# Linear attention: the values become the stationary operand in 32-column groups, and the dividing sums become a second product

## The chip, the cores and the metric

The kernel runs on one core of a Trainium2 chip. The metric is the device time of one execution in microseconds (us). The core has five engines that run their own instruction streams and meet at semaphores: TensorE (PE, matrix products; its weight loads are listed apart as PEld), VectorE (DVE), ScalarE (ACT), GpSimd (POOL) and SyncE (SP, which issues transfers). TensorE writes its products to PSUM banks of 128 partitions x 512 fp32 numbers, and VectorE and ScalarE read them from there.

## The reference

A small language model over 16 sequences of 256 tokens, width 256, fp32: embedding by four tables, softmax attention, a mixture of 8 experts (two for each token), a *linear attention*, and a second mixture of 8 experts (one for each token) with a layer norm. The change is in the linear attention, cut here to what matters:

```python
qf, kf = _compute_features(q), _compute_features(k)      # 64 positive features for each of 16 heads
kv_cum = cumsum(kf[:, :, None] * v[:, None, :])           # over the tokens up to t
k_cum  = cumsum(kf)
ctx    = einsum('bhtf,bhtfd->bhtd', qf, kv_cum)
den    = maximum(einsum('bhtf,bhtf->bht', qf, k_cum), 1e-6)
out    = (ctx / den[..., None]) @ w_out.T + b_out         # 16 heads of 16 columns side by side
```

For one head this is: scores = kf·qf over 64 features, those with a later key set to zero, ctx = scores · v, and den = the sum of a query's scores.

## The kernel before, in words

The linear attention takes two sequences at a time, a *pair* (8 pairs; the middle ones run in a hardware loop over two pairs). A pair has 16 *units*: 2 sequences x 8 groups of two heads. `pair(j, ...)` exists once for each engine, and each engine walks the same 16 steps u = 0..15. At step u TensorE does

- `products(u + 4)` (L1331): the features' projection of both heads, 128x128 by 512 columns, into one bank `F_BANK`; ScalarE takes exp and square of it (L1682, L1684) and VectorE clips and multiplies them (L1959, L1964, `features(u + 3)`);
- `scores(u + 2)` (L1343, L1344): for each of the two heads two products of 64 rows (head 0 sits on partitions 0 to 63, head 1 on 64 to 127), 256 and 128 columns. The three 128x128 blocks of a head are keys 0-127 by queries 0-127, keys 0-127 by queries 128-255, keys 128-255 by queries 128-255. VectorE multiplies them by the causal mask into `attn` (L1971, `mask(u)`), a ring of two;
- `values(u)` (L1358 to L1360): for each head and block a product with the *masked scores as the weights* (128x128, loaded anew each time) and the head's 16 values and a column of ones (`vone`, 17 columns) streaming. The out tile has queries on the partitions; column 17 is the sum that divides. The bank `AV_BANK` holds a quarter of the pair (4 units, a *part*).

After each 4 units `context` on VectorE (L1980, L1981, L1985) clips and inverts the 16 sums of each partition and divides, into `ctxv`. One pair later, at step 7, `turn_context` transposes it with 8 products (L362), ScalarE copies it (`copy_context`, L1728), at step 8 `project` multiplies by w_out (L1419), and `add_output` on VectorE (L2049) adds it to `c.h` at step 9. Around these, each engine's `pair` also holds the next pair's q, k and v (L1379, L1388, turned by L1403), the layer norms (`statistics`, `norm_scale`), and the router of the pair before (`choose`, `place`, L1433). The order on every engine is the order of the program, and everything is in the steps by hand: for TensorE the extra work stands at steps 1 and 3 (q and k), 4, 5 (v), 7, 8, 10, 12, 13, 14 and 15. The waits that tie the engines: `scores(u + 2)` needs `mask(u)` done and `features(u + 2)` done, `values(u)` needs `mask(u)`, `mask(u)` needs `values(u - 2)` done, `products(u + 1)` needs both ScalarE reads of `products(u)` done, and the first `values` of each part needs the bank read.

After pair 7 the second mixture of experts begins; its first flight is laced with the last pair's `turn_context`, `project` and router.

Of the kernel before, what the change touches and what calls it, by code (L numbers as in the profile page):

```python
# [31 lines left out]
P = 128  # L32
# [30 lines left out]
FRONT_STEPS, LINEAR_STEPS, POST_STEPS = 79, 172, 21  # L63
# [100 lines left out]
def setup(nc, ctx, c, a):  # L164
# [14 lines left out]
    def gpsimd(pool):  # L179
# [5 lines left out]
        pool.iota(c.iota8[:], [[1, EXP]], base=0, channel_multiplier=0,  # L185
                  allow_small_or_imprecise_dtypes=True).then_inc(consts, 1)
# [8 lines left out]
        pool.tensor_copy(c.causal[:, 1, :], c.ones[:]).then_inc(consts, 1)  # L195
# [4 lines left out]
        pool.wait_ge(consts, 12)  # L200
# [6 lines left out]
    def vector(dve):  # L207
# [21 lines left out]
        dve.wait_ge(consts, 12)  # L229

    return sync, gpsimd, tensor, vector

# [132 lines left out]
def front(nc, ctx, c, a):  # L366
# [63 lines left out]
    def sync(sp):  # L430
# [24 lines left out]
        for h in range(HEADS):  # L455
            r0 = HD * (h % 8)
            hh = h % 2
            sp.dma_start(c.omega[r0:r0 + HD, h // 2, hh * NF:(hh + 1) * NF].rearrange(
                "d (r m) -> d r m", r=2), a.omega[:, h].rearrange("r d m -> d r m")).then_inc(late_loaded, 16)
# [438 lines left out]
def middle(nc, ctx, c, a):  # L898
# [12 lines left out]
    V1 = HD + 1  # L911
# [17 lines left out]
    def view(area, at, k):  # L929
# [25 lines left out]
    ss, rn, rtmp = (sb(n, [P, 2 * NG]) for n in ("ss", "rn", "rtmp"))  # L955
# [3 lines left out]
    ctxT = [sb(f"ctxT{p}", [P, DC, T]) for p in two]  # L959
    x2T = [view(x_area, (12 * P, 2 * GT * D), DC), view(b2_area, None, DC)]  # L960
    lT = sb("lT", [EXP, PT * P])
# [20 lines left out]
    tiles_sum = sb("tiles_sum", [P, EXP, EXP])  # L982
# [19 lines left out]
    ctxv = [view(xT_area[q], None, PT) for q in two]  # L1002
    zT = [late_area[:, 6144:8192].rearrange("p (s k t) -> p s k t", s=2, k=DC),
          w2_area[1][:].rearrange("p (s k t) -> p s k t", s=2, k=DC)]
    vone = [sb(f"vone{q}", [P, 2, TT, HEADS, V1]) for q in two]
# [5 lines left out]
            for n in range(AT_RING)]  # L1011
    warm = sb("warm", [P, 1])
    den = sb("den", [P, TT, HEADS // 2])
    SEMS = ("copied weighted rows_summed h_summed length_known norm_known x_ready bout_added x_turned xT_ready qk_made qk_ready v_made v_ready "
            "sq_ready sq_read z_ready z_turned zT_ready "
            "ctx_turned ctxT_ready o_made o_added norm2_known x2_ready x2_turned x2T_ready lT_made lT_ready l_made "
            "logits_ready nbest_ready prob_ready took_ready r_made slots_ready kept rows_sent "
            "f_made ex_ready pr2_ready clipped feat_ready a_made a_masked av_made ctx_ready").split()
# [15 lines left out]
             "av_made": AT_RING, "ctx_ready": 1, "rows_sent": 1}  # L1034
# [25 lines left out]
    def zero_tails(engine):  # L1060

        engine.wait_ge(tails_known, 1)
        for e in range(EXP):
            r = engine.value_load(tail_i[0:1, e:e + 1], min_val=e * REGION, max_val=e * REGION + N)
            engine.dma_start(a.xg1[bass.ds(r, P), :], c.tail[:]).then_inc(tails, 16)
# [122 lines left out]
    def gpsimd(pool):  # L1188
# [73 lines left out]

        def store(u, q):
# [17 lines left out]
        unit_vectors(0)  # L1281
        store(LAST + 1, 1)
# [4 lines left out]
        add_bout(1)  # L1287
        pair(0, False, False, True, True, True)
# [32 lines left out]
    def tensor(pe, end_front):  # L1321
# [1094 lines left out]
```

## Time and profile before

| what | value |
|---|---|
| median of 3 runs | 1623.47 us (1618.77 to 1624.58) |
| the profiled execution's own time | 1614.3 us |
| its span in the profile | 1612.7 us |
| TensorE busy / weight loads / VectorE / ScalarE / GpSimd | 93% / 67% / 49% / 36% / 31% of the span |
| linear attention, first to last `values` | 805.6 to 1411.3 us |
| granted TensorE clock, mean | 0.960 of full speed |

### The profile page before, as it was taken

How to read it: one execution, taken by the hardware profiler on the slowest of the kernel's cores; microseconds unless marked ns; L12 is line 12 of the kernel's file. 1: busy time of each engine (PE TensorE's matmuls, PEld its weight loads, DVE VectorE, ACT ScalarE, POOL GpSimd, SP SyncE). 2: the span in 40 equal slices, each digit the busy share in tenths (PEclk: the TensorE clock that was granted, in tenths of full speed). 3: DMA queues.
4: the chain of work that ended last, by engine and by line, in shares of the span. 5: the costliest groups of instructions: out<-in, count | busy, mean ns of one | idle time of the engine just before them, and what ended most of it. 6: DMA issues, size and time to landing. Idle time of an engine off the chain costs nothing.

```text
span 1612.7 us, 24307 instructions
## 1 busy us (share of the span) xinstructions
PE 1494.6 (93%) x7290; PEld 1079.0 (67%) x7291; DVE 793.3 (49%) x2536; ACT 586.4 (36%) x1110; POOL 500.7 (31%) x527
## 2 busy tenths in 40 slices
PE   3798989899999999999889999999999999998995
PEld 2687878567666676666566677676667676766763
DVE  5266556610000000001467788786778786636443
ACT  0243434331221212214343454544353534345553
POOL 5556675230000000003344133241323020025665
PEclk9899999899999999999989999997999999989998
DMA  3500110432432424323011210101011012125331
GB/s 115 176 4 32 40 39 19 154 110 82 135 108 85 159 81 133 111 85 105 30 36 41 91 40 27 40 32 36 27 40 57 10 40 79 60 73 157 96 91 43
DMA packets 78507, 117.77 MB, mean 73 GB/s; under 512 B 13448, under 2 KB 61169, under 8 KB 77394
## 3 DMA queue, kind: packets, MB, share of 16 engines
q1 hardware_dynamic: 60930, 80.56, 15.9%
q0 software_dynamic: 17488, 36.10, 6.8%
q8 instruction: 45, 0.74, 0.2%
q14 instruction: 44, 0.36, 0.1%
HBM read 80.54 MB, written 41.07 MB: 75 GB/s over the span
## 4 chain that ended last, share of the span: by engine, by line
PE 75%; DVE 8%; issue 8%; POOL 4%; DMA 2%; ACT 2%; POOLq 0%; DVEq 0%; ACTq 0%; SPq 0%
PE banks L1528 14%; PE banks L1517 14%; PE banks L1331 6%; PE banks L1343 4%; PE banks L1605 4%; PE banks L1379 4%; PE banks L1619 4%; PE banks L1358 4%; PE banks L1360 3%; PE banks L1359 3%; POOL lin_w_area L469 3%; PE banks L518 2%; PE banks L362 2%; PE banks L1388 2%; PE banks L1419 2%
## 5 line engine op out<-in xcount | busy, mean ns | idle before, releaser
L1528 PE MATMUL banks<-lin_w_area,all_big 128*128 128x256 f32 x1024 | 225.7, 381 | 2.4 <-ACT all_big L1806 0.7
L1517 PE MATMUL banks<-lin_xT_area,lin_w_area 128*128 128x512 f32 x512 | 225.2, 596 | 2.4 <-ACT lin_xT_area L1815 1.4
L1528 PEld LDWEIGHTS banks<-lin_w_area,all_big 128*128 128x128 f32 x1024 | 193.2, 190 | 32.6 <-issue 5.5
L1806 ACT ACTIVATE all_big<-banks,all_b1T 128x512 f32<-128x512 f32 x128 | 87.7, 687 | 319.7 <-PE banks L1517 319.6
L1682 ACT ACTIVATE lin_w_area<-banks,all_f_shift,all_f_scale 128x512 f32<-128x512 f32 x128 | 99.4, 777 | 269.8 <-PE banks L1331 269.8
L1517 PEld LDWEIGHTS banks<-lin_xT_area,lin_w_area 128*128 128x128 f32 x512 | 97.4, 191 | 118.4 <-issue 93.7
L469 POOL DMA_INDIRECT lin_w_area<-in_L_tok_emb_dram,lin_late_area x128 | 129.1, 1008 | 71.4 <-issue 43.7
L1971 DVE TENSOR_TENSOR lin_x_area<-banks,all_causal 128x768 f32<-128x768 f32 x128 | 122.0, 953 | 19.6 <-PE banks L1360 9.0
L1265 POOL DMA_DIRECT2D out_moe<-lin_y_area x16 | 12.3, 769 | 366.2 <-issue 366.2
L2209 DVE TENSOR_TENSOR lin_y_area<-banks,lin_b_area 128x256 f32<-128x256 f32 x64 | 27.2, 424 | 194.5 <-PE banks L1528 194.5
L1343 PEld LDWEIGHTS banks<-lin_w_area 64*128 64x128 f32 x512 | 41.8, 193 | 120.0 <-issue 97.7
L1964 DVE SCALAR_TENSOR_TENSOR lin_w_area<-lin_w_area,all_f_weight 128x512 f32<-128x512 f32 x128 | 115.8, 905 | 6.2
L1343 PE MATMUL banks<-lin_w_area 64*128 64x256 f32 x512 | 95.0, 445 | 17.1 <-DVE lin_x_area L1971 16.8
L2205 DVE COPY lin_xT_area<-banks 128x512 f32<-128x512 f32 x15 | 10.4, 691 | 202.9 <-PE banks L1506 202.9
L1358 PE MATMUL banks<-lin_vone,lin_x_area 128*128 128x17 f32 x512 | 101.1, 273 | 0.0
L1360 PE MATMUL banks<-lin_vone,lin_x_area 128*128 128x17 f32 x512 | 99.0, 269 | 0.0
L1359 PE MATMUL banks<-lin_vone,lin_x_area 128*128 128x17 f32 x512 | 98.3, 268 | 0.0
L1358 PEld LDWEIGHTS banks<-lin_vone,lin_x_area 128*128 128x128 f32 x512 | 79.6, 196 | 15.3 <-issue 1.6
L480 POOL DMA_INDIRECT rows_moe<-lin_late_area x64 | 62.9, 983 | 77.6 <-DVE lin_late_area L355 58.1
L1360 PEld LDWEIGHTS banks<-lin_vone,lin_x_area 128*128 128x128 f32 x512 | 81.0, 200 | 0.0
L1359 PEld LDWEIGHTS banks<-lin_vone,lin_x_area 128*128 128x128 f32 x512 | 80.4, 198 | 0.0
L1331 PE MATMUL banks<-lin_late_area,all_omega 128*128 128x512 f32 x128 | 73.1, 655 | 6.0 <-ACT lin_w_area L1684 4.1
(317 smaller groups left out, 2652.1 us busy)
## 6 DMA issues: line engine op xcount, KB each, us to landing
lin_w_area<-in_L_ffn_W_dram SPq DMA_DIRECT2D x32, 1024.0 KB, 8.0
rows_moe<-lin_w_area SPq DMA_DIRECT2D x8, 1024.0 KB, 10.8
lin_x_area<-rows_moe SPq DMA_DIRECT2D x16, 512.0 KB, 9.7
out_moe<-lin_y_area POOLq DMA_DIRECT2D x16, 512.0 KB, 8.9
lin_xn<-rows_moe SPq DMA_DIRECT2D x39, 128.0 KB, 2.1
all_big<-in_L_ffn_expert_w_dram SPq DMA_DIRECT2D x8, 512.0 KB, 7.7
lin_y_area<-all_h SPq DMA_DIRECT2D x8, 512.0 KB
lin_late_area<-in_L_ffn_expert_w_dram SPq DMA_DIRECT2D x8, 512.0 KB, 5.6
```

Of the source, the lines that this page charges most:

```text
L469: pool.indirect_dma_start(c.cat[:, n, EMB_AT[i]:EMB_AT[i] + EMB_D[i]], None, a.emb[i], bass.IndirectOffsetOnAxis(ap=row_now[:, i, n:n + 1] ...
L1331: pe.matmul(F_BANK, c.omega[:, g, :], zT[parity(q, u)][:, p, g // HALF, :], start=True, stop=True).then_inc(s["f_made"], 1)
L1343: pe.matmul(out[:, 0:T], f[r, T:T + P], f[r, 0:T], start=True, stop=True)
L1358: pe.matmul(out[0], at[:, hh, 0, :], v[:, p, 0, head, :], start=True, stop=True)
L1359: pe.matmul(out[1], at[:, hh, 1, :], v[:, p, 0, head, :], start=True, stop=False)
L1360: ins = pe.matmul(out[1], at[:, hh, 2, :], v[:, p, 1, head, :], start=False, stop=True)
L1517: ins = pe.matmul(H_BANKS[n % 2], W1[q][:, k, n * P:(n + 1) * P], mxT[q][:, k, :], start=k == 0, stop=k == DC - 1)
L1528: ins = pe.matmul(Y_BANKS[t % 2][:, 0:D], hT[q][:, k, t * P:(t + 1) * P], W2[q][:, k, :], start=k == 0, stop=k == HC - 1)
L1682: act.activation(ex[u % RING][:], F_BANK, ACT.Exp, scale=c.f_scale[:], bias=c.f_shift[:])\
L1806: act.activation(hT[q][:, n, :], H_BANKS[n % 2], ACT.Gelu, bias=c.b1T[:, bass.ds(e * HC + n, 1)])\
L1964: dve.scalar_tensor_tensor(feat[u % RING][:], ex[u % RING][:], c.f_weight[:], pr2[u % RING][:], ALU.mult, ALU.mult).then_inc(s["feat_ready ...
L1971: dve.tensor_tensor(attn[u % AT_RING][:].rearrange("p h b t -> p h (b t)"), a_banks(u)[:, :, 0:3 * P], c.causal[:].rearrange("p b t -> p ( ...
```

## The change

`values` changes its operands' roles. The weights are now 32 columns of `vz`, which holds for each two heads [16 values, 16 zeros, 16 values]; the columns are taken so that the head's values fall in the first or second half of the 32, and the other half gets zeros. The masked scores stream: first blocks 0 and 1 together (256 columns), then block 2 (128 columns). The two heads of a unit write to two of the four 32-partition quarters of `AV_BANK` (columns 0:256), and heads of even and odd `g` add up in the same quarter. A second product of the same streams with weights taken from a strip of zeros and ones (`strip`; of the 32 columns taken SLOT = 4 are ones, at a place that tells the group of heads) gives the dividing sums, in the other two quarters, columns 256:512. The result now has the heads' columns on the partitions and the tokens along the columns, which is what `project` wants.

Which heads sit in a unit changes with it (`unit_head`), by another placement of omega. After a part, ScalarE copies the values (`copy_values`, 128x256) and VectorE adds the sums (`add_dens`, 128x256) to `den`, one after the other, and then the bank is free. With the last part VectorE clips and inverts all sums of the pair (`rden`, 128x256). One pair later, at step 6, `spread_dens` brings them with four 128x128 by 256 products with a 0/1 matrix `sel` to the layout of the values, at step 8 VectorE multiplies (`divide`, two of 128x512), and `project` follows. `turn_context`, `copy_context` and `context` are gone. On VectorE, `features(u + 3)` now stands ahead of the part's work. Room is made by sharing constants, and the tails of the rows in DRAM are copied from DRAM.

```diff
         def values(j, q, u):
             p, g = u // GP, u % GP
             pe.wait_ge(s["a_masked"], made(j, u, "a_masked"))
             if u % HALF == 0:
-                pe.wait_ge(s["ctx_ready"], j * (UNITS // HALF) + u // HALF + 1)
-            at, v = attn[u % AT_RING], vone[q]
-            for hh in two:
-                head = 2 * g + hh
-                k = head % HEADS % (2 * HALF)
-                out = [AV_BANK[:, (t * 2 * HALF + k) * V1:(t * 2 * HALF + k + 1) * V1] for t in two]
-                pe.matmul(out[0], at[:, hh, 0, :], v[:, p, 0, head, :], start=True, stop=True)
-                pe.matmul(out[1], at[:, hh, 1, :], v[:, p, 0, head, :], start=True, stop=False)
-                ins = pe.matmul(out[1], at[:, hh, 2, :], v[:, p, 1, head, :], start=False, stop=True)
+                pe.wait_ge(s["av_read"], j * PARTS + u // HALF + 1)
+            at, v = attn[u % AT_RING], vz[q]
+            kind = g % 2
+            slot = (2 * p + g // HALF) * 2 + kind
+            ones_at = QUAD - SLOT * (slot + 1)
+            for t, cols in ((0, (0, T)), (1, (P, T))):
+                begin, end = kind == 0 and t == 0, kind == 1 and t == TT - 1
+                for hh in two:
+                    head = unit_head(g, hh)
+                    at_row = head % 8 // 2 * QUAD
+                    v_at = head // 2 * 3 * HD + kind * HD
+                    pe.matmul(AV_BANK[at_row:at_row + QUAD, cols[0]:cols[1]], v[:, p, t, v_at:v_at + QUAD],
+                              at[:, hh, 2 * t:2 + t, :], start=begin, stop=end)
+                for hh in two:
+                    at_row = (unit_head(g, hh) % 8 // 2 + 2) % 4 * QUAD
+                    ins = pe.matmul(AV_BANK[at_row:at_row + QUAD, T + cols[0]:T + cols[1]],
+                                    strip[:, ones_at:ones_at + QUAD], at[:, hh, 2 * t:2 + t, :], start=begin, stop=end)
             ins.then_inc(s["av_made"], 1)
...
-        def turn_context(j, q):
-            pe.wait_ge(s["ctx_ready"], j * (UNITS // HALF) + UNITS // HALF + AHEAD["ctx_ready"])
+        def spread_dens(j):
+            pe.wait_ge(s["den_known"], j + 1)
             for p in two:
-                turn_tiles(pe, c, E[p], ctxv[q][:, p * TT:(p + 1) * TT], DC).then_inc(s["ctx_turned"], 1)
+                for k in range(DC):
+                    ins = pe.matmul(E[p][:, k * T:(k + 1) * T], sel[:, 2 * p + k, :], rden[:], start=True, stop=True)
+                ins.then_inc(s["den_spread"], 1)
...
+        def copy_values(j, q, part):
+            act.wait_ge(s["av_made"], made(j, part * HALF + HALF - 1, "av_made"))
+            act.activation(ctxT[q][part // 2][:, part % 2, :], AV_BANK[:, 0:T], ACT.Copy).then_inc(s["av_kept"], 1)
...
+        def add_dens(j, part):
+            dve.wait_ge(s["av_kept"], j * PARTS + part + 1)
+            made_now = AV_BANK[:, T:2 * T]
+            if part == 0:
+                if not first(j):
+                    dve.wait_ge(s["den_known"], j)
+                dve.tensor_copy(den[:], made_now).then_inc(s["av_read"], 1)
+                return
+            dve.wait_ge(s["av_read"], j * PARTS + part + AHEAD["av_read"])
+            dve.tensor_tensor(den[:], den[:], made_now, ALU.add).then_inc(s["av_read"], 1)
+            if part == PARTS - 1:
+                dve.wait_ge(s["av_read"], (j + 1) * PARTS + AHEAD["av_read"])
+                if not first(j):
+                    dve.wait_ge(s["den_spread"], turn(j - 1, 1))
+                step.run(dve.tensor_scalar(den[:], den[:], 1e-6, None, ALU.max))
+                dve.reciprocal(rden[:], den[:]).then_inc(s["den_known"], 1)
+
+        def divide(j, q):
+            for p in two:
+                dve.wait_ge(s["den_spread"], turn(j, p))
+                flat = ctxT[q][p].rearrange("p k t -> p (k t)")
+                dve.tensor_tensor(flat, flat, E[p][:], ALU.mult).then_inc(s["ctxT_ready"], 1)
...
@@ vector: def pair
-                if u == 0 and (finish or not first(j)):
-                    context(j - 1, 1 - q, UNITS // HALF - 1)
-                if u and u % HALF == 0:
-                    context(j, q, u // HALF - 1)
                 if u + 3 < UNITS or prepare:
                     features(j, u + 3)
+                if u == 0 and (finish or not first(j)):
+                    add_dens(j - 1, PARTS - 1)
+                if u and u % HALF == 0:
+                    add_dens(j, u // HALF - 1)
+                if finish and u == 8:
+                    divide(j - 1, 1 - q)
```

## Rows read from the trace of the kernel before

**Rows 1.** The page: span, then busy us (share of the span) and instructions of each engine

```profile
span 1612.7 us, 24307 instructions
PE 1494.6 (93%) x7290; PEld 1079.0 (67%) x7291; DVE 793.3 (49%) x2536; ACT 586.4 (36%) x1110; POOL 500.7 (31%) x527
```

**Rows 2.** Windows: length, then PE, PEld, DVE, ACT, POOL busy, clock, DMA, GB/s

```profile
1200.74:1245.11 44.37, 44.37 (x260) 31.53 (x259) 36.93 (x86) 19.28 (x40) 12.38 (x10) 1.00 0.13 48
1245.11:1266.84 21.73, 20.55 (x136) 15.19 (x135) 19.60 (x61) 10.80 (x19) 0.98 (x1) 0.92 0.08 25
1266.84:1276.44 9.60, 9.60 (x66) 6.54 (x65) 5.04 (x10) 6.28 (x13) 2.35 (x1) 1.00 0.00 1
```

**Rows 3.** Timeline of TensorE, one step of pair 5: start us, us, engine, line

```profile
1245.11 1.02 PE L1331 MATMUL banks<-lin_w_area,all_omega 128*128 128x512 f32 x2
1246.06 0.71 PE L1343 MATMUL banks<-lin_w_area 64*128 64x256 f32 x4
...
1246.92 0.40 PE L1358 MATMUL banks<-lin_vone,lin_x_area 128*128 128x17 f32 x2
...
1248.28 0.68 PE L1331 MATMUL banks<-lin_w_area,all_omega 128*128 128x512 f32 x1
```

**Rows 4.** Timeline of TensorE in the tail: eight transposes, and one `project`

```profile
1423.33 1.04 PE L362 MATMUL banks<-all_ident,lin_xT_area 128*128 128x128 f32 x8
...
1425.51 3.62 PE L1419 MATMUL banks<-all_woutT,lin_ctxT 128*128 128x256 f32 x16
```

**Rows 5.** Weight loads by form, 800 to 1412 us: busy us, mean ns, idle before

```profile
L1360 PEld LDWEIGHTS banks<-lin_vone,lin_x_area 128*128 128x128 f32 x512 | 81.0, 200 | 0.0
...
L1433 PEld LDWEIGHTS banks<-lin_b_area,all_gateT 128*8 128x8 f32 x28 | 2.5, 90 | 3.5
```

**Rows 6.** Timeline of a run of eight 512-column products, and a load within it

```profile
1043.96 3.68 PE L1379 MATMUL banks<-all_wqkvT,lin_turned_area 128*128 128x512 f32 x8
...
1044.47 0.19 PEld L1379 LDWEIGHTS banks<-all_wqkvT,lin_turned_area 128*128 128x128 f32 x1 [0.24 <-issue]
```

**Rows 7.** Groups by form over pair 5: VectorE work near the new work in kind

```profile
L1985 DVE TENSOR_TENSOR lin_xT_area<-banks,lin_den 128x256 f32<-128x256 f32 x5 | 2.1, 424 | 0.2
L2021 DVE TENSOR_TENSOR lin_vone<-banks,all_bqkv 128x512 f32<-128x512 f32 x2 | 1.4, 692 | 1.1 <-PE banks L1388 1.0
L1981 DVE RECIPROCAL lin_den<-lin_den 128x16 f32<-128x16 f32 x4 | 1.0, 253 | 0.1
...
L2067 DVE RECIPROCAL lin_psum_p<-lin_psum_p 128x4 f32<-128x4 f32 x1 | 0.2, 169 | 0.0
```

**Rows 8.** Timeline of VectorE, steps 8 and 9 of pair 5

```profile
1237.11 0.96 DVE L1971 TENSOR_TENSOR lin_x_area<-banks,all_causal 128x768 f32<-128x768 f32 x1 [0.19 <-DVE lin_rn L116]
...
1239.26 0.75 DVE L1964 SCALAR_TENSOR_TENSOR lin_w_area<-lin_w_area,all_f_weight 128x512 f32<-128x512 f32 x1
...
1242.14 0.96 DVE L1971 TENSOR_TENSOR lin_x_area<-banks,all_causal 128x768 f32<-128x768 f32 x1 [0.30 <-DVE lin_rn L116]
...
1244.33 2.30 DVE L1964 SCALAR_TENSOR_TENSOR lin_w_area<-lin_w_area,all_f_weight 128x512 f32<-128x512 f32 x1
```

**Rows 9.** Timeline of GpSimd at that time

```profile
1242.09 4.00 POOL L1222 TENSOR_TENSOR lin_late_area<-lin_late_area,lin_rn 128x1024 f32<-128x1024 f32 x2 [7.84 <-DVEq L2040]
```

**Rows 10.** Timeline of VectorE at step 12: the part's work, then the next features

```profile
1257.76 0.16 DVE L1980 TENSOR_SCALAR lin_den<-banks 128x16 f32<-128x16 f32 x1
...
1258.59 0.42 DVE L1959 TENSOR_SCALAR lin_w_area<-lin_w_area 128x512 f32<-128x512 f32 x1
```

**Rows 11.** Timeline of TensorE at step 12

```profile
1257.99 0.71 PE L1343 MATMUL banks<-lin_w_area 64*128 64x256 f32 x4 [1.01 <-DVE lin_x_area L1971]
```

**Rows 12.** Timeline of three engines at the border of pairs 5 and 6

```profile
1275.72 0.17 DVE L1980 TENSOR_SCALAR lin_den<-banks 128x16 f32<-128x16 f32 x1 [4.42 <-PE banks L1360]
...
1276.20 1.08 ACT L1701 ACTIVATE lin_turned_area<-banks 128x512 f32<-128x512 f32 x2 [1.73 <-PE banks L362]
...
1280.65 0.71 PE L1343 MATMUL banks<-lin_w_area 64*128 64x256 f32 x4
```

More of the change, by code:

```diff
@@ L954, in middle, with lT_of @@
     NG = TT * 2 * HEADS
-    ss, rn, rtmp = (sb(n, [P, 2 * NG]) for n in ("ss", "rn", "rtmp"))
+    ss, rn = (sb(n, [P, 2 * NG]) for n in ("ss", "rn"))
     norm = PairNorm(sb, "norm")
     shift = sb("shift", [P, PT])
-    ctxT = [sb(f"ctxT{p}", [P, DC, T]) for p in two]
+    apart = carve(xT_area[0])
+    sel, den, strip, rtmp, tiles_sum = (apart(k) for k in ([P, 4, P], [P, T], [P, 2 * QUAD - SLOT], [P, 2 * NG], [P, EXP, EXP]))
+    odd = carve(xT_area[1])
+    ctxT = [[sb(f"ctxT{p}", [P, DC, T]) for p in two], [odd([P, DC, T]) for p in two]]
     x2T = [view(x_area, (12 * P, 2 * GT * D), DC), view(b2_area, None, DC)]
-    lT = sb("lT", [EXP, PT * P])
+    rden = sb("rden", [P, T])
+    def lT_of(j):
+        last = isinstance(j, int) and j == PAIRS - 1
+        return xT_area[0][0:EXP, 0:PT * P] if last else turned_area[0:EXP, PT * P:2 * PT * P]
     rows_out = view(y_area, None, PT)
@@ L1261, in pair, with build_sel @@
                 add_bout(j + 2)
+        def build_sel():
+            pool.memset(sel[:], 0.0).then_inc(s["sel_zeroed"], 1)
+            wait_apart(pool, c.passed, s["sel_zeroed"], 1)
+            for k in range(4):
+                for half in two:
+                    at = sel[:, k, half * 2 * QUAD:(half + 1) * 2 * QUAD].rearrange("p (c t i) -> p c t i", c=2, t=2)
+                    pool.affine_select(out=at, in_=at, compare_op=ALU.not_equal, fill=1.0,
+                                       base=(half - 1) * 2 * QUAD - 2 * SLOT * k, channel_multiplier=1,
+                                       pattern=[[-QUAD, 2], [-SLOT, 2], [0, HD]]).then_inc(s["sel_built"], 1)
         def store(u, q):
@@ L1475, in pair @@
                     make_v(j + 1)
-                if finish and u + early == 7:
+                if finish and u == 6:
                     if prepare:
@@ L1480, in pair @@
                         pe.wait_ge(s["slots_ready"], j - 1)
-                    turn_context(j - 1, 1 - q)
-                if finish and u + early == 8:
-                    project(j - 1)
+                    if not place:
+                        pe.wait_ge(s["sel_built"], 8)
+                    spread_dens(j - 1)
+                if finish and u == 8:
+                    project(j - 1, 1 - q)
                 if prepare and u == (11 if opening else 10):
@@ L1644, in tensor @@
         pe.wait_ge(s["slots_ready"], PAIRS - 1)
-        turn_context(PAIRS - 1, 1)
+        spread_dens(PAIRS - 1)
         turn_hidden(0)
-        project(PAIRS - 1)
+        project(PAIRS - 1, 1)
         downs(0, e)
@@ L1766, in pair @@
             for u in range(UNITS):
+                if u == 0 and (finish or not opening):
+                    copy_values(j - 1, 1 - q, PARTS - 1)
+                if u and u % HALF == 0:
+                    if place and u == HALF:
+                        act.wait_ge(s["o_made"], turn(j - 2, 1))
+                    copy_values(j, q, u // HALF - 1)
                 if u + LEAD < UNITS or prepare:
@@ L1780, in pair @@
                     squares(j + 1, u - 8 if opening else u // 4)
-                if finish and u + early == 8:
-                    copy_context(j - 1)
                 if finish and u + early == 12:
@@ L2193, in pair @@
                     statistics(j + 2, norm)
-                if finish and u + early == 9:
+                if finish and u == 9:
                     add_output(j - 1)
@@ L2261, in vector @@
         pair(PAIRS - 1, 1, True, True, False, False)
-        context(PAIRS - 1, 1, UNITS // HALF - 1)
+        add_dens(PAIRS - 1, PARTS - 1)
         place(PAIRS - 2)
+        divide(PAIRS - 1, 1)
         add_output(PAIRS - 1)
```

90 lines of the change are left out of this document (45 added, 45 removed).

## The prediction

> **What bounds the kernel now.** The page comes first: TensorE is busy for 93% of the span, VectorE for 49% [rows 1]. That share is a mean over stages, so the second view is the busy time by window, set to one middle pair (pair 5, 75.7 us, the three windows together) [rows 2]. In the first and the last window TensorE has no gap at all: 44.37 of 44.37 and 9.60 of 9.60 us. In the middle one, steps 9 to 13, it has gaps (20.55 of 21.73), the clock falls to 0.92, and VectorE is busy for 19.60 of 21.73 us. The third view is the timeline, which says who is late there: at step 12 `scores` waited 1.01 us for the causal mask of VectorE [rows 11]. So some three quarters of a pair are bound by TensorE and one quarter by VectorE's queue. A faster `values` is worth its full price in the first kind and nothing in the second. One more row counts: at step 9 a feature product takes 2.30 us where the one before took 0.75, and GpSimd works from 1242.09 on [rows 8, 9]. VectorE's late steps begin there.
>
> **The change on TensorE.** `values` of one unit runs from 1246.92 to 1248.28, 1.36 us, for twelve matmul records of 17 columns [rows 3]: 0.113 us from start to start, with a 128-column weight load for each. After the change there are sixteen records: four streams of 256 columns twice over, and four of 128 twice over. What they cost hangs on whether the four column groups stream together. The trace has no product in any column group but the first. The nearest row is `scores`: two streams of 256 and two of 128, each twice, in two *row* groups. A 256-column record costs 3.62/16 = 0.226 us when in a row [rows 4], so one after another `scores` would take 4 x 0.226 + 4 x 0.113 = 1.36 us. It takes 1246.06 to 1246.92 = 0.86 us [rows 3], so the row groups do run together: 2 x 0.226 + 2 x 0.113 = 0.68, and 0.18 for the first load and for letting the array run empty. Bounds for the new `values`: all four groups together, 0.86 us; two at a time, 2 x 0.68 + 0.18 = 1.54 us; one after another, 4 x 0.68 = 2.7 us. I take 0.86, since `scores` is the nearest row, a group of the array's columns being as separate as one of its rows. Saved: 0.50 us a unit; lost in the worst case: 1.35 us a unit.
>
> The Trainium skill speaks both for and against this. "TensorE: Matmul & The Clock Gate", Part 3, gives a measured speedup of 2.38 for three column groups; by that figure four groups would come to roughly 2.7/3 = 0.9 us, an estimate, close to the value taken. The same part says that a weight load overlaps a matmul in flight only where the row group differs. All four column groups use all rows, so by that rule no load of the new `values` would be hidden. What this case shows of it is the next paragraph.
>
> A load of 128 columns starts at 1044.47, inside a run of eight 512-column products that use all rows themselves, and the run keeps its pace: 3.68 us for eight [rows 6]. So loads are hidden there, with the same rows on both sides; whether they are across column groups no row shows. Bare, sixteen loads would cost between four times 0.09 us (a load of 8 columns, the four groups side by side) and sixteen times 0.09 [rows 5]: `values` at 1.2 to 2.3 us. This is a rival below.
>
> `turn_context` goes (eight transposes, 1.04 us, 0.9 from start to start) and `spread_dens` comes: four products of 256 columns, eight records, 8 x 0.226 = 1.8 us [rows 4]. Net +0.9 us a pair, in a step where TensorE has no gap.
>
> **On VectorE and ScalarE.** `context` took 1257.76 to 1258.59 = 0.83 us a part [rows 10], 3.3 a pair. New: four `add_dens` of 128x256 from PSUM at 0.42, the clip of 128x256 at no more than that, 0.3 taken, `divide` twice 0.69 [rows 7], and the reciprocal of 128x256. The latter is the unknown: 4 numbers a partition take 0.169 us, 16 take 0.253, so 0.007 us for each number [rows 7]: 0.25 + 240 x 0.007 = 1.9 us. If the step were mostly start-up it would be 0.42 like L1985. I take 1.9. Sum 1.7 + 0.3 + 1.9 + 1.4 = 5.3, so +2.0 us a pair. ScalarE loses two copies of 128x512 (1.08 as two in a row [rows 12]) and gains four of half the size, some 0.4 each; it is idle for half of each window [rows 2], so that is free but at the border below.
>
> **Where it lands in a pair of 75.7 us.**
>
> *Steps 14, 15 and 0 to 5* (TensorE without a gap): eight units save 8 x 0.50 = 4.0 us. At the border some comes back. The last part's values end near 1275.6. `context` then took 1275.72 to about 1276.6. Now ScalarE's copy stands in its queue behind two copies that end at 1277.3 [rows 12]; then 0.4 for it, 0.4 for `add_dens`, 0.3 and 1.9 for clip and reciprocal, and only then the mask of step 1 (0.95): done at 1281.2 and some signalling. TensorE wants it for `scores` at step 1, at 1280.65 before [rows 12] and 0.50 sooner after the change. A wait of about 1.2 us. So -2.8.
>
> *Steps 6 to 8*: three units save 1.5, `spread_dens` costs 0.9. But `project` now waits for `divide`, which stands on VectorE behind the mask of step 8 (ends 1238.07 [rows 8]), features (1.3), `add_dens` (0.4) and 1.4 for itself: 1241.2, against 1240.9 for TensorE. And VectorE's step 9 starts 1.0 us later than 1242.14 (+0.4 +1.4 -0.8).
>
> *Steps 9 to 13* (VectorE's queue): the savings of TensorE do nothing but for the last 0.5 of step 13. The stretch starts 1.0 later and gets 0.4 back at step 12. Steps 6 to 13 together: about +0.1.
>
> Sum: -2.7 us a pair. The clock takes some of that: the middle window already fell to 0.92 [rows 2], when TensorE had gaps, and it now gets 2 us more of them. Half of a further stretch at half clock for each pair, like that of the middle window (0.08 x 21.73 = 1.7 us), is an estimate of 0.9. So -1.8 for each of the six pairs that both prepare and finish (1 to 6): -10.8. Pair 0 waits for GpSimd's sums at step 5 and has no finish, and pair 7 waits for its chain of norm and router; I give them -2 each. The tail gets `spread_dens` for the transposes, +0.9. Total -10.8 - 4 + 0.9 = -13.9 us. Against the profiled execution that is 1614.3 - 13.9 = 1600.4 us, with a span of 1612.7 - 13.9 = 1598.8; it lies 9.2 us under the median of 1623.47, so by the median 1609.6, rounded to 1610 (-0.8%). The constants that share room, the strip, and the tails' copy from DRAM cost nothing: GpSimd is 31% busy and these lie before the stage or in transfers that later flights wait for; uncovered, they would be under 2 us.
>
> About 0.5% (8 us) is what a measurement of this kernel can tell from no change.
>
> **The rivals.**
>
> 1. *The column groups take turns.* For it: no row shows a second column group. Against it: the row groups run together. `values` is 2.7 us, +1.35 a unit, +21.6 + 0.9 a pair, less the 3 us that TensorE waited in steps 9 to 13: +19 x 8 = +155 us, 1778 us. It decides from a `values` above 1.4 us on. Chance 0.12; this is the rival on the slower side.
>
> 2. *Loads lie bare, or groups run two by two.* `values` 1.2 to 1.6 us: -0.1 to +0.2 a unit, and with `spread_dens`, the border and VectorE's 2 us each pair is 1 to 3 us longer: +6 to +22, 1630 to 1645 us. Chance 0.14. The rule on loads of the skill's clock-gate page would lead here; the load inside the run of full-width products [rows 6] speaks against it.
>
> 3. *The part's new chain binds.* `values` at 0.86, but the first one of each part waits for ScalarE's copy and then for an `add_dens` that stands behind the features: at step 12 and 8 the mask's end + 1.3 + 0.4, where `scores` end 1.0 after it; with the reciprocal, 3 to 4 us a pair, all that was won: 1620 to 1628 us. The rows for it are the wait at step 12 [rows 11] and VectorE's 19.60 of 21.73 [rows 2]. Chance 0.08.
>
> The forecast has 0.66. Its own range is 1593 (no new stall at the border, reciprocal 0.4, no further clock loss) to 1628.
>
> **Range and chances.** 1592 to 1636 leaves out rival 1 (0.12), the dear half of rival 2 (0.05) and a little below (0.03). Faster by over 0.5%: two thirds of the forecast's chance and a bit of rival 3, 0.47. Slower: rival 1, over half of rival 2, a little of the rest, 0.23. Same: 0.30.
>
> **What would show it.** In the profile after: matmul records of 32 weight columns that start in fours within some tens of ns, and a step without extra work near 2.7 us where it was 3.17; if a step is 4.5 us, rival 1. VectorE's reciprocal of 128x256 near 1.9 us. Waits of `scores` for the mask at step 1 and still at steps 11 to 13; waits of `values` for `add_dens` longer than 1 us at each part would mean rival 3. The pair's length near 74 us. Wrong by most would be the 0.86, which no row of a column group backs, and then the clock, of which I only extend what one window shows.

## The result: 1580.4 us against 1624.0, and the profile after

The changed kernel took 1580.37 us (median of 4 runs, 1577.62 to 1583.50), the one before 1624.03 beside it (4 runs, 1618.77 to 1629.87): a ratio of 0.9731, with a 95% interval from 0.9692 to 0.9770. Measured again on another chip it was 1579.89 against 1617.84, ratio 0.9768 (0.9744 to 0.9792). So the change is worth 38 to 44 us. The forecast was 13.9 us, and the result lies below its range.

The page after begins with the two lines that answer to [rows 1]. TensorE is busy for 84.6 us less, VectorE for 22 us more:

```profile
span 1576.0 us, 25356 instructions
PE 1410.0 (89%) x7802; PEld 951.0 (60%) x7803; DVE 815.5 (52%) x2504; ACT 588.5 (37%) x1126; POOL 502.2 (32%) x536
```

The timeline of TensorE, a step of pair 5 without a wait, answers to [rows 3]:

```profile
1205.00 1.02 PE L1365 MATMUL banks<-lin_w_area,all_omega 128*128 128x512 f32 x2
1205.95 0.71 PE L1377 MATMUL banks<-lin_w_area 64*128 64x256 f32 x4
...
1206.81 0.41 PE L1400 MATMUL banks<-lin_x_area,lin_vz 128*32 128x256 f32 x2
1206.83 0.41 PE L1404 MATMUL banks<-lin_x_area,lin_xT_area 128*32 128x256 f32 x2
1207.05 0.39 PE L1400 MATMUL banks<-lin_x_area,lin_vz 128*32 128x256 f32 x2
...
1207.27 0.28 PE L1400 MATMUL banks<-lin_x_area,lin_vz 128*32 128x128 f32 x2
...
1207.60 0.70 PE L1457 MATMUL banks<-lin_rden,lin_xT_area 128*128 128x256 f32 x2
```

The two heads' products (L1400) and the two products for the sums (L1404) start 0.02 us apart, the second pass 0.24 us later. The four products of a pass run side by side, each in its own column group. `values` takes 1206.81 to 1207.60 = 0.79 us where it took 1.36, and the step without extra work 2.60 where it took 3.17: 0.57 us saved, against 0.50 forecast.

The windows of pair 5, cut at the same steps as [rows 2] (steps 0 to 8, 9 to 13, 14 and 15), and then the stage from 790 to 1370 us:

```profile
1174.51:1218.25 43.74, 40.62 (x296) 24.06 (x295) 38.18 (x83) 19.21 (x41) 10.87 (x9) 1.00 0.14 49
1218.25:1239.83 21.58, 16.35 (x155) 9.90 (x155) 19.58 (x56) 11.03 (x20) 2.48 (x2) 1.00 0.08 25
1239.83:1248.93 9.10, 8.37 (x74) 4.77 (x73) 6.63 (x13) 6.29 (x13) 2.47 (x1) 1.00 0.00 0
790.00:1370.00 580.00, 509.98 (x3998) 299.51 (x3996) 482.05 (x1088) 276.95 (x531) 170.46 (x151) 0.97 0.15 48
```

This pair got only 1.3 us shorter (74.4 against 75.7), and TensorE now has gaps in all three stretches, 65.3 of 74.4 us busy. Steps 9 to 13 took 21.58 us against 21.73, as VectorE's queue had it. The forecast had 1.8 us for such a pair, so here the change is worth *less* than forecast, and yet the whole is worth about three times the forecast. The clock of this pair was 1.00 but for the 0.92 of the middle window before. The rest of the gain has to lie in other pairs.

Three stretches show where. Each runs from the second `values` of a pair to the second of the next, in pair 0 (there from the very first), pair 4 and pair 6; first the kernel before, then the changed one:

```profile
805.60:892.46 86.86, 79.26 (x441) 56.29 (x439) 59.87 (x125) 38.10 (x70) 37.93 (x31) 0.88 0.19 59
1119.05:1202.56 83.51, 81.96 (x459) 58.52 (x457) 61.12 (x153) 35.84 (x70) 24.58 (x21) 0.89 0.11 32
1278.26:1352.76 74.50, 73.58 (x450) 52.37 (x448) 55.08 (x133) 30.25 (x58) 8.61 (x8) 0.98 0.19 65
```

```profile
803.43:881.37 77.94, 64.42 (x509) 36.77 (x507) 59.45 (x118) 40.03 (x76) 40.42 (x40) 0.93 0.21 68
1102.41:1176.36 73.95, 66.81 (x522) 39.64 (x520) 62.19 (x148) 36.63 (x74) 24.68 (x21) 0.98 0.13 37
1250.79:1320.10 69.31, 64.12 (x515) 37.70 (x513) 57.82 (x131) 30.59 (x60) 8.61 (x8) 1.00 0.20 70
```

These three got 8.9, 9.6 and 5.2 us shorter, 23.7 of the 32.5 us that the whole run from the first to the last `values` got shorter (602.9 to 570.4). In pairs 0 and 4 the kernel before ran at 0.88 and 0.89 of full clock, the changed one at 0.93 and 0.98. In the third the clocks are nearly the same, 0.98 and 1.00; there VectorE is busy for 58 us where the stretches of pairs 1 to 5 after the change have 61 to 65, and more of TensorE's saving is kept.

VectorE's new pieces and the wait at the border of pairs 5 and 6, by time; they answer to [rows 12]:

```profile
1249.70 0.39 ACT L1777 ACTIVATE lin_xT_area<-banks 128x256 f32<-128x256 f32 x1
...
1250.13 0.42 DVE L2038 TENSOR_TENSOR lin_xT_area<-lin_xT_area,banks 128x256 f32<-128x256 f32 x1 [1.86 <-ACT lin_xT_area L1777]
...
1250.58 0.29 DVE L2043 TENSOR_SCALAR lin_xT_area<-lin_xT_area 128x256 f32<-128x256 f32 x1
...
1250.91 1.75 DVE L2044 RECIPROCAL lin_rden<-lin_xT_area 128x256 f32<-128x256 f32 x1
...
1252.58 0.90 DVE L2023 TENSOR_TENSOR lin_x_area<-banks,all_causal 128x768 f32<-128x768 f32 x1
...
1253.62 0.71 PE L1377 MATMUL banks<-lin_w_area 64*128 64x256 f32 x4 [0.92 <-DVE lin_x_area L2023]
```

The copy 0.39, the add 0.42, the clip 0.29, the reciprocal 1.75 and then the mask, and TensorE waits 0.92 us: as worked out (0.4, 0.4, 0.3, 1.9, 1.2).

Who waits for whom from 790 to 1375 us has the new main wait of TensorE, `scores` for the mask. It was 16.8 us in 17 waits in the same stage before; [rows 11] is one of those.

```profile
PE banks L1377 <- DVE lin_x_area L2023: 51.3, 43, 5.7
```

### The profile page after: what moved, and what is told of

Same layout as the page of the kernel before. It is cut to its first block, busy times and chain, and to the rows that moved or that the text cites. A ratio compares the mean times of both kernels' runs of the same rounds, so it can differ in the third digit from the quotient of the medians.

```text
span 1576.0 us, 25356 instructions
## 1 busy us (share of the span) xinstructions
PE 1410.0 (89%) x7802; PEld 951.0 (60%) x7803; DVE 815.5 (52%) x2504; ACT 588.5 (37%) x1126; POOL 502.2 (32%) x536
## 4 chain that ended last, share of the span: by engine, by line
PE 62%; DVE 14%; issue 12%; POOL 6%; ACT 3%; DMA 2%; DVEq 0%; POOLq 0%; ACTq 0%; SPq 0%
PE banks L1566 14%; PE banks L1577 14%; POOL lin_w_area L481 5%; PE banks L1654 4%; PE banks L1365 4%; PE banks L1668 4%; PE banks L1424 4%; PE banks L1400 3%; PE banks L1377 3%; DVE lin_x_area L2023 2%; PE banks L530 2%; DVE lin_w_area L2011 2%; PE banks L1433 2%; DMA lin_w_area<-in_L_tok_emb_dram,lin_late_area 1%; PE banks L588 1%
## 5 line engine op out<-in xcount | busy, mean ns | idle before, releaser
L1377 PE MATMUL banks<-lin_w_area 64*128 64x256 f32 x512 | 92.6, 433 | 51.3 <-DVE lin_x_area L2023 51.3
L1377 PEld LDWEIGHTS banks<-lin_w_area 64*128 64x128 f32 x512 | 41.2, 187 | 151.0 <-issue 123.6
L1400 PE MATMUL banks<-lin_x_area,lin_vz 128*32 128x256 f32 (+1 forms) x1024 | 112.2, 341 | 6.7 <-DVE lin_xT_area L2038 4.4
L1404 PE MATMUL banks<-lin_x_area,lin_xT_area 128*32 128x256 f32 (+1 forms) x1024 | 112.1, 342 | 0.0
L2011 DVE TENSOR_SCALAR lin_w_area<-lin_w_area 128x512 f32<-128x512 f32 x128 | 73.4, 574 | 29.0 <-ACT lin_w_area L1731 28.6
L1400 PEld LDWEIGHTS banks<-lin_x_area,lin_vz 128*32 128x32 f32 x1024 | 50.5, 111 | 45.2 <-issue 11.9
L1733 ACT ACTIVATE lin_w_area<-banks 128x512 f32<-128x512 f32 x128 | 75.2, 588 | 0.0
L1668 PE MATMUL banks<-lin_late_area,lin_w_area 128*128 x312 | 72.9, 383 | 2.2 <-ACT lin_w_area L1927 2.1
```

Of the source, the lines that this page charges most:

```text
L1377: pe.matmul(out[:, 0:T], f[r, T:T + P], f[r, 0:T], start=True, stop=True)
L1400: pe.matmul(AV_BANK[at_row:at_row + QUAD, cols[0]:cols[1]], v[:, p, t, v_at:v_at + QUAD], at[:, hh, 2 * t:2 + t, :], start=begin, stop=end)
L1404: ins = pe.matmul(AV_BANK[at_row:at_row + QUAD, T + cols[0]:T + cols[1]], strip[:, ones_at:ones_at + QUAD], at[:, hh, 2 * t:2 + t, :], sta ...
L1668: ins = pe.matmul(y_bank[q][:, 0:D], hidT[q][:, k, :], W2r[:, bass.ds(e[q] * HC1 + k, 1), :], start=k == 0, stop=k == HC1 - 1)
L2011: dve.tensor_scalar(ex[u % RING][:], ex[u % RING][:], EXP_LO, EXP_HI, ALU.max, ALU.min)\
```

## The experiments

Two theories. *A: TensorE's time.* The saving on TensorE is kept in more steps than the forecast thought, and the cost on VectorE is smaller. *B: the clock.* The kernel before ran this stage in part at half clock, and with the new `values` the clock falls for less of the time; the forecast had this term with the wrong sign (+5.4 us).

**The kernel before, twelve more times** (no edit), for its clock run by run.

> The kernel before, unchanged, for its clock run by run. Theory A (the gain beyond the forecast is TensorE time): its runs differ little in granted clock, 0.003 at most, and the times do not follow it; the change's 44 us then have to be found in the steps. Theory B (a good part is clock: the changed kernel meets fewer stretches at half clock): the granted clock varies by 0.01 or more from run to run and lies below the changed kernel's 0.971 to 0.973, and each 0.01 of it goes with 8 to 16 us.

Its median was 1616.37 us, from 1613.23 to 1634.38, and the other runs of the kernel before on that chip went from 1606.27 to 1631.05. The granted clock, a mean over the span, went from 0.940 to 0.967, its median 0.956; a line through these 35 runs gives 9.4 us for each 0.01 (correlation -0.82). The changed kernel had 0.964 to 0.973, median 0.972. 0.016 at that slope is 15 us. That is an estimate, and a rough one: the mean over the span also takes in stretches outside the linear attention. One of 20.5 us at half clock, from 19.4 us on, stands in the profile of these runs (the one of 1634.4 us) and not in the first of 1614.3 us. It lowers the mean by 0.006 and moves the first `values` by 1.2 us only. The stage from 790 to 1370 us in the two profiled executions of the kernel before, first the one of 1614.3 us, then one of 1634.4:

```profile
790.00:1370.00 580.00, 557.00 (x3308) 395.64 (x3307) 438.13 (x1055) 263.48 (x496) 166.17 (x138) 0.95 0.14 44
```

```profile
790.00:1370.00 580.00, 558.61 (x3200) 397.39 (x3198) 426.06 (x1008) 256.46 (x478) 167.18 (x138) 0.92 0.14 44
```

TensorE is busy for 96% in both, and the clock is at 0.95 and 0.92: at its lower level (1.2 instead of 2.4 GHz) for a tenth and a sixth of the stage. After the change it is 0.97 with TensorE busy for 88%. So more idle time did not mean a lower clock. That is theory B's pattern, but not yet a cause.

Gaps have their part all the same. In the trace of the kernel before, each of the ten falls of the clock between 800 and 1400 us comes with 0.4 to 2.8 us of TensorE's idle time in the 5 us before it (a length chosen for this count), and only 13% of all the moments in that stage have as much behind them. For the nine falls after the change it is 1.7 to 3.8 us.

**Only the width of the streams** in the kernel before: 128 columns through each product of `values` in place of 17. The outputs of neighbouring heads overlap, so the result is not kept; the count of products, the weight loads and all other work stay.

```diff
+            wide = v[:].rearrange("p s t h e -> p s t (h e)")
...
-                out = [AV_BANK[:, (t * 2 * HALF + k) * V1:(t * 2 * HALF + k + 1) * V1] for t in two]
-                pe.matmul(out[0], at[:, hh, 0, :], v[:, p, 0, head, :], start=True, stop=True)
...
+                lo = head * 9
+                out = [AV_BANK[:, (t * 2 * HALF + k) * V1:(t * 2 * HALF + k) * V1 + P] for t in two]
+                pe.matmul(out[0], at[:, hh, 0, :], wide[:, p, 0, lo:lo + P], start=True, stop=True)
...
```

> The kernel before with 128 columns streaming through each of the values' products in place of 17 (the numbers are wrong; the weight loads, the count of products and everything else stay). A weight load's pace of 0.11 us has room for 128 columns at full clock, so TensorE's time hardly grows. Theory B (the values' 17-column streams are what lets the clock fall; the changed kernel streams all the time): the granted clock rises from about 0.956 to 0.97 or more and the time falls by 8 to 16 us. Theory A (clock is not touched by what streams): clock 0.956 and no gain, or up to 5 us slower for the wider streams.

1594.94 us (1592.53 to 1596.11) against 1616.48; ratio 0.9858 (0.9829 to 0.9887), clock 0.973 to 0.981. The kernel streams more than seven times the columns in `values` and is 21.5 us faster, more than the 8 to 16 expected. The timeline has `values` of one unit, and the window is the stage as above:

```profile
1246.39 0.49 PE L1360 MATMUL banks<-lin_vone,lin_x_area 128*128 128x128 f32 x2
1246.72 0.39 PE L1361 MATMUL banks<-lin_vone,lin_x_area 128*128 128x128 f32 x2
...
1247.61 0.39 PE L1362 MATMUL banks<-lin_vone,lin_x_area 128*128 128x128 f32 x2
1247.83 1.04 PE L1405 MATMUL banks<-all_ident,lin_late_area 128*128 128x128 f32 x8
```

```profile
790.00:1370.00 580.00, 551.37 (x3395) 395.00 (x3395) 448.13 (x1077) 267.51 (x504) 169.95 (x144) 0.99 0.14 45
```

`values` takes 1.44 us, 0.08 *more* than before, and the clock is 0.99 where it was 0.95 and 0.92. Nothing else was touched but the numbers that come out. The gaps are still there. The same wait of 1.01 us at step 12 of pair 5 ([rows 11]) ends at 1257.99 in the kernel before and at 1245.53 in this one; the windows of 15 us from 3 us ahead of that are, first before and then here:

```profile
1255.00:1270.00 15.00, 13.99 (x92) 10.43 (x91) 13.71 (x46) 8.87 (x16) 0.00 (x0) 0.89 0.01 1
```

```profile
1245.53 0.71 PE L1343 MATMUL banks<-lin_w_area 64*128 64x256 f32 x4 [1.01 <-DVE lin_x_area L1973]
1242.00:1257.00 15.00, 12.89 (x95) 10.08 (x92) 13.68 (x48) 9.12 (x17) 0.00 (x0) 1.00 0.00 1
```

With narrow streams around it the gap was followed by a fall of the clock, with wide ones it was not, though a second gap follows it there. Theory B is shown for the kernel before: its 17-column streams between weight loads cost 21 us through the clock, and somewhat more, since the wide ones keep TensorE busy for 0.08 us a unit longer. (Whether other numbers in the same work matter to the clock was not tested apart.) Between this kernel and the changed one there are 14.5 us (1594.9 to 1580.4) or 18.5 by the spans of the profiles (1594.5, 1576.0). The forecast without its clock term was 19.3.

The clock record of each trace says how long TensorE ran at its lower level between the first and the last `values`:

| kernel | first to last `values`, us | TensorE idle | at the lower clock |
|---|---|---|---|
| before | 602.9 | 20.1 | 64.9 |
| before, the run of 1634.4 us | 620.3 | 18.6 | 105.8 |
| before, 128 columns | 586.6 | 26.0 | 10.2 |
| before, a block left out (below) | 571.4 | 44.5 | 61.4 |
| before, both edits (below) | 562.2 | 53.3 | 13.7 |
| changed | 570.4 | 67.3 | 30.7 |
| changed, two column groups (below) | 600.8 | 29.9 | 10.2 |

The two rows of the kernel before give a price: 17.4 us for 40.9 us more at the lower clock, 0.43 for each. The column on the right goes by the width of the streams first: 61 to 106 us with 17 columns, 10 to 31 with 128 or more. Among the wide ones it rises with the idle time, from 10.2 to 30.7. So gaps still count there, but for less.

**Less TensorE time, nothing else**: the kernel before without the product for keys 0-127 by queries 128-255 of each head (that part of the result is left out).

```diff
-                pe.matmul(out[1], at[:, hh, 1, :], v[:, p, 0, head, :], start=True, stop=False)
-                ins = pe.matmul(out[1], at[:, hh, 2, :], v[:, p, 1, head, :], start=False, stop=True)
+                ins = pe.matmul(out[1], at[:, hh, 2, :], v[:, p, 1, head, :], start=True, stop=True)
```

> The kernel before with the middle score block of each head left out of the values (keys 0-127 by queries 128-255): 8 instead of 12 matmul records a unit, so 0.45 us less TensorE time a unit and nothing added on VectorE or ScalarE. Theory A (a saving on TensorE is kept in all steps but 9 to 13 of the middle pairs, so the forecast lost too much to the added VectorE work and to the clock): 11 of 16 units keep it in six pairs, nearly all in pairs 0 and 7: -40 to -50 us. The forecast's own account for such a kernel (no wait at the border, no spread, half a clock stretch more a pair): -4 a pair, about -30 us. If VectorE's queue bound nearly all steps: -15 us or less.

1579.58 us against 1616.42, ratio 0.9772 (0.9732 to 0.9813), clock 0.953 to 0.965, as low as before. That is 36.8 us (30 to 43 by the interval) of 57.6 that TensorE had less, so a TensorE saving alone is kept to about two thirds. The value sits between the forecast's account and theory A's, and the interval reaches both. The table has the other half of the answer: TensorE was idle for more than twice as long as before, and ran at the lower clock for 61.4 us in place of 64.9. The forecast had said half a clock stretch more a pair.

**Both edits together.**

> The kernel before with both edits: the middle block left out (0.45 us less TensorE time a unit) and 128 columns streaming. Theory B says that the two add up: 37 us from the first, which kept a clock of 0.958, and some 10 to 20 us from the clock: 1560 to 1570 us with a clock of 0.97 or more. Theory A: no gain over the first edit alone, 1578 us.

1571.25 us against 1617.84, ratio 0.972 (0.9692 to 0.9749), clock 0.971. The wider streams give another 8 us on top of the first edit (its four runs took 1577.05 to 1583.47, these 1568.59 to 1571.82), less than the 10 to 20 expected. So the two add, but not in full: 47.7 us less at the lower clock were worth 8 here. That with less TensorE time the slow stretches hide in part behind VectorE's work would explain it, but was not tested.

**Two column groups in place of four** in the changed kernel (the sums land in wrong places and nothing is added up over products; the count and the size of the products are the same).

```diff
-                begin, end = kind == 0 and t == 0, kind == 1 and t == TT - 1
+                begin, end = True, True
...
-                    at_row = head % 8 // 2 * QUAD
+                    at_row = g // 2 % 2 * 2 * QUAD + hh * QUAD
...
-                    at_row = (unit_head(g, hh) % 8 // 2 + 2) % 4 * QUAD
+                    at_row = g // 2 % 2 * 2 * QUAD + hh * QUAD
```

> The changed kernel with the four products of a unit put on two column groups instead of four (the sums land in the wrong places, the work is the same). If products on one group take turns and those on two run together: values 1.45 to 1.55 us a unit against 0.8 with four, and a time near the kernel before: 1615 to 1650 us. If groups did not matter and the gain came from fewer weight columns: no change against the changed kernel, 1580 us.

1609.52 us against 1616.42, ratio 0.996 (0.9938 to 0.9982). `values` by time:

```profile
1207.41 0.63 PE L1400 MATMUL banks<-lin_x_area,lin_vz 128*32 128x256 f32 x4
1207.87 0.60 PE L1404 MATMUL banks<-lin_x_area,lin_xT_area 128*32 128x256 f32 x4
1208.30 0.39 PE L1400 MATMUL banks<-lin_x_area,lin_vz 128*32 128x128 f32 x4
1208.52 0.39 PE L1404 MATMUL banks<-lin_x_area,lin_xT_area 128*32 128x128 f32 x4
```

The next product (q and k, L1424) starts at 1208.84, so `values` takes 1.43 us. That is a little slower than the 1.36 of before, with `spread_dens` and VectorE's new work on top, and still the time is 7 us lower, under the 1615 to 1650 expected. The clock was 0.972 to 0.978, and the stage had 10.2 us at the lower level in place of 64.9. TensorE gains nothing in `values` here, so the clock is the only gain that the record shows, and it outweighs all that the change adds.

**One column group** for all four products, with the same change to `begin` and `end`.

```diff
-                    at_row = head % 8 // 2 * QUAD
+                    at_row = g % 4 * QUAD
...
```

> The changed kernel with all four products of a unit on one column group (the sums land in the wrong places, the work is the same); it is the price of the forecast's first rival. Values 2.6 to 2.8 us a unit, +1.35 against the kernel before, less what TensorE waited: 1740 to 1790 us. If column groups were not what makes the new values fast: 1580 us.

1744.9 us (one run), clock 0.983. `values` runs from 1200.93 to the next product at 1203.65, 2.7 us, the upper bound of the forecast:

```profile
1200.93 1.05 PE L1400 MATMUL banks<-lin_x_area,lin_vz 128*32 128x256 f32 x4
1201.82 1.03 PE L1404 MATMUL banks<-lin_x_area,lin_xT_area 128*32 128x256 f32 x4
...
1203.12 0.60 PE L1404 MATMUL banks<-lin_x_area,lin_xT_area 128*32 128x128 f32 x4
1203.65 1.12 PE L1424 MATMUL banks<-all_wqkvT,lin_turned_area 128*128 128x512 f32 x2
```

From one group to four is 165 us. This is the price of the forecast's first rival: +128 us against the kernel before on that chip, where the forecast had +155. Its sum had no gain from the clock either, and the stage had 3.4 us at the lower level in this trace.

**The features' clip left out** in both kernels (`tensor_scalar` with EXP_LO and EXP_HI; 0.45 us of VectorE a unit).

> The kernel before without the clip of the exponentials. VectorE binds steps 9 to 13 only (the forecast's reading): five times 0.45 in each of six pairs, at most 14 us faster than before, 1603 to 1610 us. If VectorE bound more of it: 20 us and more.

> The changed kernel without the clip of the exponentials (0.45 us less VectorE time a unit, 7.2 us a pair; no number changes here, since none is near the bounds). If VectorE's queue now binds most steps: 25 to 40 us faster than the changed kernel. If only steps 9 to 13 as before: 10 to 18 us.

Before: 1589.83 against 1616.48, ratio 0.9824 (0.9787 to 0.9862). After: 1539.11, ratio 0.951 (0.9473 to 0.9547). So 0.45 us of VectorE a unit, 57.6 us in all, is worth 27 us in the kernel before and 41 in the changed one. The change has moved the bound to VectorE for the greater part; the changed kernel without the clip had 20.5 us at the lower clock in place of 30.7, which is 4 us of the 41 by the price above. Before, my expectation allowed at most 14 us. The trace of that run has 34.1 us at the lower clock in place of 64.9, which at 0.43 is 13 us, an estimate; what is left, 13 us, is within what the forecast's reading allows. So it is not shown that VectorE counted for more than steps 9 to 13 in the kernel before.

**Clip and reciprocal at step 3** of the next pair.

```diff
-            if part == PARTS - 1:
+        def invert_dens(j):
...
+                if u == 3 and (finish or not first(j)):
+                    invert_dens(j - 1)
```

> The changed kernel with the clip and reciprocal of the sums moved from step 0 to step 3 of the next pair, where VectorE has least to do and three steps ahead of its reader. If they make TensorE wait at the border for the mask of step 1, as the forecast had it (1.2 us a pair): 6 to 10 us faster than the changed kernel, 1570 to 1575 us. If VectorE's queue binds from there to step 8 anyway, or the wait is elsewhere: 1578 to 1582 us.

1574.63 us against 1616.48, ratio 0.974 (0.9715 to 0.9766). Then once more beside the changed kernel on one chip:

> The changed kernel, unchanged, on the same chip as the next three. Both theories: 1578 to 1583 us; clock 0.970 to 0.974, against 0.956 to 0.958 for the kernel before.

> The changed kernel with clip and reciprocal at step 3, once more beside the unchanged one. If the border wait of the forecast is real: 5 to 8 us faster than the changed kernel on this chip. If the 6 us seen so far were between chips: equal within 2 us.

1579.89 us for the changed kernel, clock 0.971, and 1575.15 for this one (1574.68 to 1576.47), ratios 0.9768 and 0.975. The trace of the moved version has no wait of TensorE at the border of pairs 5 and 6, where the changed kernel waits 0.92 us. So the border wait is real, and by the medians worth about 5 us. The ranges of the runs overlap a little (1574.28 to 1581.45 and 1574.68 to 1576.47). This is the fastest version that leaves nothing out.

**The sums ahead of the features.**

```diff
+                if u == 0 and (finish or not first(j)):
+                    add_dens(j - 1, PARTS - 1)
+                if u and u % HALF == 0:
+                    add_dens(j, u // HALF - 1)
                 if u + 3 < UNITS or prepare:
                     features(j, u + 3)
...
```

> The changed kernel with the part's sums added ahead of the features, where the division stood before. If the order makes the first values of each part wait (the forecast's third rival, 1 us at steps 8 and 12): 5 to 15 us faster. If VectorE's queue is what binds, the order only moves the wait from the values to the scores: within 3 us of the changed kernel, or slower, since the reciprocal then stands ahead of the features as well.

1598.52 us against 1617.84, ratio 0.989 (0.986 to 0.992): 19 us slower than the changed kernel. The second theory had the direction, and neither had the size. VectorE by time at the border:

```profile
1190.60 0.42 DVE L2038 TENSOR_TENSOR lin_xT_area<-lin_xT_area,banks 128x256 f32<-128x256 f32 x1 [4.67 <-ACT lin_ctxT L1777]
...
1191.39 1.75 DVE L2044 RECIPROCAL lin_rden<-lin_xT_area 128x256 f32<-128x256 f32 x1
1193.06 0.36 DVE L2011 TENSOR_SCALAR lin_w_area<-lin_w_area 128x512 f32<-128x512 f32 x1
```

VectorE stands idle for 4.67 us for the last part's values, and the features that it could have made meanwhile come behind the reciprocal. In the changed kernel the same wait is 1.86 us, with the features done. So the moved line in VectorE's `pair`, which the forecast did not price, is what keeps the new chain cheap. Part of the 19 us may be clock: first to last `values` has 47.8 us at the lower level here and 34.1 in the changed kernel on that chip, 6 us by the price above.

## Why the prediction was wrong, step by step

*The column groups.* Right: 0.79 us for 0.86 taken, at the lower of the bounds, and the experiments with two groups and one put 1.43 and 2.7 us beside it, close to the upper ones. The loads lie hidden although all groups use all rows, against the rule of the Trainium skill that the forecast weighed ("TensorE: Matmul & The Clock Gate", Part 3). The reason given for 0.86, that a column group is as separate as a row group, had no row behind it; it came true.

*The work on VectorE and ScalarE.* Right: 1.75 us for the reciprocal (1.9), 0.42, 0.29, and the wait at the border 0.92 us (1.2).

*The sum in time.* About right in total, and in part by luck. Without the clock term it was -19.3 us, and 14.5 to 18.5 us lie between the changed kernel and the one with wide streams. But the parts were off both ways. Cut at the second `values` of each pair, the stretches of pairs 1 to 5 are 1.0 to 2.5 us shorter than with wide streams, where -2.7 was worked out for a pair, and the wide streams are themselves up to 1.3 us a pair dearer than the narrow ones; the first is 4.0 shorter, where -2 was given to pair 0, and the stretch from pair 6 to 7 3.9 (81.95 and 73.17 us with wide streams, 77.94 and 69.31 changed). In a middle pair TensorE now waits outside steps 9 to 13 too: 3.1 of the 43.7 us of steps 0 to 8, where the forecast had only the border.

*The clock.* This is the step that failed: "The clock takes some of that". I read the 0.92 of the middle window as the price of TensorE's gaps, and so gave the changed kernel, with more gaps, half a further stretch at half clock a pair, +5.4 us. The falls do come right behind gaps, so that reading of the window was not wrong. What was wrong is the step from more gaps to more time at half clock. The runs show that it hangs on what streams: a block left out more than doubled TensorE's idle time and left the time at the lower clock as it was (61.4 us for 64.9), and widening the 17-column streams alone took it to 10.2 us and gave -21.5 us, with TensorE as busy as before (551 us of 580 against 557). The changed kernel streams 128 and 256 columns, has three times the idle time of before, and 30.7 us at the lower clock.

What that is worth in the changed kernel no run shows by itself. It has 34.2 us less at the lower clock: at the 0.43 of the kernel before that is 15 us, at the price that the kernel with both edits paid (8 for 47.7) it is 6, and if TensorE bound every moment of it 17. With the +5.4 of the wrong sign, 11 to 22 of the 24 to 30 us that are missing between 13.9 and 38 to 44 are the clock's.

*The rest.* The saving a unit was 0.57 us and not 0.50, and the first and the last but one stretch gained more than they were given; these are the other terms that were too small. The reference point hid the clock as well. The profiled execution lay 9.2 us under the median, and I took that as a constant offset. It had a mean clock of 0.960, where the median of the 35 runs was 0.956, so that a part of the offset is clock too.

*The rivals.* Groups in turn were priced at +155 us against the kernel before and measured at +128; two by two at +6 to +22, and the kernel with two groups took 7 us less than before. Neither sum had a gain from the clock, which the traces of both show; how much of the difference is the clock's was not separated. The third rival, that the part's new chain binds, did not happen: `values` waited for the sums for 6.7 us in 13 waits over the whole stage, none above 0.8 us. Its opposite order, the sums ahead of the features, took 1598.5 us.

## What to carry to other kernels

A product with few columns behind a full weight load cost its load's time on TensorE here, and the clock as well. So look at the granted clock even where TensorE is 96% busy, and ask what streams around a gap before taking the gap alone as the reason. Where a stage runs below full clock, take two profiles at different clocks before costing a change, since a change of what streams moves the clock for every product around it. Look at more than one pair: the middle pair chosen here was one of the least disturbed. Small outputs can go into column groups side by side. On the engine that reads them, put the work that waits behind the work that doesn't.

## What the runs showed of the hardware that was not expected

- TensorE's clock fell to its lower level for parts of a stage with TensorE busy for 96% of it (0.95 and 0.92), each time with idle time of TensorE just before, and stayed at 0.99 when 128 columns streamed in place of 17 in the same products, with 1.44 us of `values` in place of 1.36. A gap of 1.01 us at the same place was followed by a fall in the one (0.89 over 15 us) and not in the other (1.00).
- Four fp32 products with 128 rows in four column groups start within 0.02 us of each other, with different data streaming in each, and the sixteen records of a unit take 0.79 us, where one column group takes 2.7 us for them.
- One row group did not wait for the other: `scores` issues both products of head 0 ahead of those of head 1, but the timeline has all four 256-column records (L1377, from 1205.95) ahead of the 128-column ones.
- VectorE's reciprocal takes 1.75 us for 256 fp32 numbers a partition, where a clip of the same tile takes 0.29.
